# One software pipeline over pairs of tiles in place of block-by-block phases, with four or five QR pair steps in each of fourteen attention steps

## The diff under test

The three blocks become one pipeline of 24 attention steps (3 blocks x 8 tiles). A pair of tiles goes through layer norm, modulation, fc1, gelu and fc2 a few steps behind its attention, while later tiles, and tiles of the next block, are in attention. fc1 works on 256 columns instead of 512. The rotation runs by pairs inside the steps. The QR chain stands in the first 14 attention steps: three steps at the start, then five per step in steps 0 to 4, four in steps 5 to 9, five in steps 10 to 13, in three groups per step (for instance two, one, two). The exponentials use one pair of PSUM banks, in steps 3 to 7. ScalarE applies the layer norm instead of VectorE; VectorE weights block 0's heads instead of GpSimd. Below are the schedule, TensorE's list, VectorE's list for block 0, and of ScalarE the layer norm, gelu and the list behind block 0; `chain(n)` works the next n QR steps on the engine that calls it.

```diff
-CH_STATS, CH_APPLY = 1, 1
-CH_L0 = [(1, 1, 1), (1, 1, 1), (1, 1, 1), (1, 1, 1), (1, 1, 1), (1, 1, 1), (1, 1, 1), (1, 1, 1),
-         (1, 0, 1), (1, 0, 1), (1, 0, 1)]
-CH_L1 = 2
-EXPM = 5 + SQUARINGS
-EXPM_AT = [(), (), (), (), (0, 1), (2, 3), (4, 5), (6, 7), (8,), (9,), ()]
-
-
-def share(steps, i, places):
-
-    return steps * (i + 1) // places - steps * i // places
+ROW2 = R + 2
+KN = NB * HT
+TILES = NB * T
+STEPS = TILES + 4
+CH_START = 3
+CH_AT = [(2, 1, 2)] * 5 + [(1, 2, 1)] * 5 + [(2, 2, 1)] * 4
+PIVOTS_AT = next(s for s in range(len(CH_AT)) if CH_START + sum(map(sum, CH_AT[:s + 1])) >= PAIR_STEPS)
+SQUARE_SETS = 2 * SQUARINGS - 1
+EXPM_SETS = 5 + SQUARE_SETS
+EXPM_AT = [(), (), (), (0, 1), (2, 3, 4), (5, 6, 7), (8, 9, 10), (11, 12, 13)]
+
+
+def lagged(pairs, in_first, later):
+    at = [None] * STEPS
+    for k in pairs:
+        at[2 * k + (in_first if k < HT else later)] = k
+    return at
+
+
+XC_AT = lagged(range(KN), 4, 3)
+FC1_AT = lagged(range(KN), 5, 4)
+FC2_AT = lagged(range(KN), 6, 5)
+QKV_AT = lagged(range(1, KN), -2, -1)
...
+            chain(CH_START)
+            pe.wait_ge(silu_done, 1)
+            modulation(0)
+            transpose_a(0)
+            project_qkv(0)
+            transpose_a(1)
+
+            for s in range(T):
+                k = s // 2
+                a_ch, b_ch, c_ch = CH_AT[s]
+                if s % 2 == 0 and k + 1 < HT:
+                    project_qkv(k + 1)
+                if FC2_AT[s] is not None:
+                    fc2(FC2_AT[s], (0,))
+                chain(a_ch)
+                if FC1_AT[s] is not None:
+                    fc1(FC1_AT[s], 0, MC)
+                if FC2_AT[s] is not None:
+                    fc2(FC2_AT[s], (1,))
+                sum_products(s)
+                chain(b_ch)
+                if s == 0:
+                    rotation_generators()
+                if 1 <= s < NB:
+                    modulation(s)
+                if XC_AT[s] is not None:
+                    transpose_c(XC_AT[s])
+                expm_here = EXPM_AT[s]
+                for e in expm_here[0:1]:
+                    expm(e)
+                if s >= 2:
+                    o_transpose(s - 2)
+                for e in expm_here[1:2]:
+                    expm(e)
+                if s >= 2:
+                    project(s - 2)
+                if s % 2 == 1 and k + 2 < HT:
+                    transpose_a(k + 2)
+                if s == T - 1:
+                    transpose_a(HT)
+                for e in expm_here[2:]:
+                    expm(e)
+                chain(c_ch)
+                if s == T - 1:
+                    project_qkv(HT)
+
+            for s in range(T, TILES):
+                k = s // 2
+                a_ch, b_ch, c_ch = CH_AT[s] if s < len(CH_AT) else (0, 0, 0)
+                first = s < T + 2
+                if s % 2 == 0:
+                    if FC1_AT[s] is not None:
+                        fc1(FC1_AT[s], 0, 2)
+                    chain(a_ch)
+                    if s > T:
+                        probs_transpose(s - 1)
+                    if FC2_AT[s] is not None:
+                        fc2(FC2_AT[s], (0,))
+                    if first:
+                        o_transpose(s - 2)
+                    if s > T:
+                        values(s - 1)
+                    qk_transpose(k)
+                    if FC2_AT[s] is not None:
+                        fc2(FC2_AT[s], (1,))
+                    chain(b_ch)
+                    if FC1_AT[s] is not None:
+                        fc1(FC1_AT[s], 2, MC)
+                    if k + 1 >= 2 * HT and k + 1 < KN:
+                        rot_transpose(k + 1)
+                    if first:
+                        project(s - 2)
+                    if s > T:
+                        o_transpose(s - 1)
+                    if k + 1 >= 2 * HT and k + 1 < KN:
+                        rot_project(k + 1)
+                    if s > T:
+                        project(s - 1)
+                    if k + 1 >= 2 * HT and k + 1 < KN:
+                        rot_turn(k + 1)
+                    chain(c_ch)
+                    scores(s)
+                    if k + 1 >= 2 * HT and k + 1 < KN:
+                        rot_back(k + 1)
+                    if XC_AT[s] is not None:
+                        transpose_c(XC_AT[s])
+                else:
+                    if first:
+                        o_transpose(s - 2)
+                    if FC2_AT[s] is not None:
+                        fc2(FC2_AT[s], (0,))
+                    chain(a_ch)
+                    if first:
+                        project(s - 2)
+                        transpose_a(k + 1)
+                        fc1(FC1_AT[s], 0, 2)
+                    probs_transpose(s - 1)
+                    if FC2_AT[s] is not None:
+                        fc2(FC2_AT[s], (1,))
+                    if k + 1 < KN and not first:
+                        transpose_a(k + 1)
+                    if FC1_AT[s] is not None and not first:
+                        fc1(FC1_AT[s], 0, 2)
+                    values(s - 1)
+                    if k + 1 < KN:
+                        project_qkv(k + 1)
+                    chain(b_ch)
+                    scores(s)
+                    if FC1_AT[s] is not None:
+                        fc1(FC1_AT[s], 2, MC)
+                    o_transpose(s - 1)
+                    if XC_AT[s] is not None:
+                        transpose_c(XC_AT[s])
+                    project(s - 1)
+                    chain(c_ch)
+
+            last = TILES - 1
+            fc1(KN - 2, 0, 2)
+            probs_transpose(last)
+            fc1(KN - 2, 2, 3)
+            values(last)
+            fc1(KN - 2, 3, MC)
+            o_transpose(last)
+            project(last)
+            fc2(KN - 2, (0, 1))
+            transpose_c(KN - 1)
+            fc1(KN - 1, 0, MC)
+            fc2(KN - 1, (0, 1))
 
...
+            for s in range(T):
+                k = s // 2
+                a_ch, b_ch, c_ch = CH_AT[s]
+                if s >= 2:
+                    weigh_heads(s - 2)
+                if XC_AT[s] is not None:
+                    stats_c(XC_AT[s])
+                if s >= 1:
+                    sum_probs(s - 1)
+                chain(a_ch)
+                if FC2_AT[s] is not None:
+                    gate2(FC2_AT[s], (0, 1))
+                shift_scores(s)
+                chain(b_ch)
+                if 1 <= s < NB:
+                    modulation(s)
+                if s == NB - 1:
+                    generators()
+                if XC_AT[s] is not None:
+                    modulate_c(XC_AT[s])
+                expm_here = EXPM_AT[s]
+                for e in expm_here[0:2]:
+                    expm(e)
+                if s >= 2:
+                    gate1(s - 2)
+                if s % 2 == 1 and k + 2 < HT:
+                    modulate_a(k + 2)
+                if s == T - 2:
+                    stats_a(HT)
+                if s == T - 1:
+                    modulate_a(HT)
+                for e in expm_here[2:]:
+                    expm(e)
+                chain(c_ch)
...
+            def apply(k, stat, ready, done):
+                a.wait_ge(stat, k + 1)
+                t0 = 2 * (k % HT)
+                link(a.mul(nm[:, t0:t0 + 2], mv[:, t0:t0 + 2, 0], -1.0))
+                a.wait_ge(ready, k + 1)
+                for t in pair_tiles(k):
+                    ins = a.activation(nb[:, t:t + 1], nm[:, t:t + 1], ACT.Copy, scale=rstd[:, t:t + 1])
+                link(ins)
+                for t in pair_tiles(k):
+                    ins = a.activation(xn[:, t, :], x[:, t, :], ACT.Identity, bias=nb[:, t:t + 1], scale=rstd[:, t:t + 1])
+                ins.then_inc(done, 1)
...
+            def gelu(k, first, stop):
+                if k >= 2:
+                    a.wait_ge(m_ps, 2 * k - 2)
+                for m in range(first, stop):
+                    i = MC * k + m
+                    a.wait_ge(h_ps, i + 1)
                     rows = min(P, MLP - P * m)
-                    a.activation(hT[0:rows, m, HTOK * h:HTOK * (h + 1)], ps[0:rows, 4 + i % 2, :],
-                                 ACT.Gelu if n < 2 else ACT.Gelu_apprx_tanh).then_inc(gelu_done, 1)
+                    a.activation(hT[0:rows, k % 2, m, :], ps[0:rows, fc1_banks(k)[m % 2], 0:PT_],
+                                 ACT.Gelu if k < 2 * HT else ACT.Gelu_apprx_tanh).then_inc(gelu_done, 1)
...
+            for s in range(T, TILES):
+                k = s // 2
+                first = s < T + 2
+                if s % 2 == 0:
+                    if FC1_AT[s] is not None:
+                        gelu(FC1_AT[s], 0, 2)
+                    if s > T:
+                        probs_out(s - 1)
+                    if XC_AT[s] is not None:
+                        apply_c(XC_AT[s])
+                    if first:
+                        o_out(s - 2)
+                    qk_out(k)
+                    spread_keys(k)
```

(229 more changed lines are left out.)

1261 lines of the change are left out of this document (548 added, 713 removed).

## The program it belongs to

```python
# block 0: attention over the 16 heads of each token; block 1: attention over tokens, with
# normalised q and k; block 2: attention over tokens
def block(x, c):
    ada = silu(c) @ ada_w + ada_b
    shift_msa, scale_msa, gate_msa, shift_mlp, scale_mlp, gate_mlp = split(ada, 6)
    x = x + gate_msa * attention(modulate(layernorm(x), shift_msa, scale_msa))
    x = x + gate_mlp * mlp(modulate(layernorm(x), shift_mlp, scale_mlp))   # 144 -> 576 -> gelu -> 144
    return x
# rotation, before block 2
U, _ = qr(P)                       # P 144 x 64
R = expm(A)                        # A: one skew 64 x 64 matrix per sequence, from silu(cond) @ W.T + b
z = einsum('btn,nd->btd', x, U)
...
```

## Baseline

| what | value |
|---|---|
| median of 3 runs | 510.8 us (507.62 to 512.49) |
| profiled execution | 511.11 us, span 509.3 us |
| granted TensorE clock, mean | 0.786 of full |
| TensorE busy | 384.4 us, 75% of the span |
| VectorE busy | 308.9 us, 61% |
| GpSimd busy | 170.2 us, 33% |
| ScalarE busy | 117.4 us, 23% |
| chain that ended last | TensorE 53%, VectorE 30%, issue 6%, DMA 4%, ScalarE 4% |

### One profiled run, no edit

One profiled execution on the slowest core, in us unless ns is written; L12 is line 12 of the kernel. 1 busy time (PEld: TensorE's weight loads), 2 busy tenths in 40 slices (PEclk: granted clock), 3 DMA queues, 4 the chain that ended last, 5 costly groups with the idle time before them and its releaser, 6 DMA issues.

```text
span 509.3 us, 8382 instructions
## 1 busy us (share of the span) xinstructions
PE 384.4 (75%) x3153; PEld 259.8 (51%) x3153; DVE 308.9 (61%) x1124; ACT 117.4 (23%) x201; POOL 170.2 (33%) x175
## 2 busy tenths in 40 slices
PE   2988848537699757979785378896799767987797
PEld 2655537436588633348543145464449433455336
DVE  5494675773677664577858977998311354565411
ACT  1021100001023311200026433321231204763130
POOL 4279485908464626001237000001103014052103
PEclk9989777766799966985597555555799867999899
DMA  8970550104101110000520000000000000000001
GB/s 195 239 171 0 98 103 11 13 0 89 24 9 14 14 14 0 1 0 1 135 58 0 0 1 2 1 2 0 2 0 1 1 1 0 1 3 2 0 1 46
DMA packets 30472, 15.98 MB, mean 31 GB/s; under 512 B 22232, under 2 KB 29152, under 8 KB 30352
## 3 DMA queue, kind: packets, MB, share of 16 engines
q1 hardware_dynamic: 29644, 14.01, 13.5%
q10 hardware_dynamic: 788, 1.44, 1.2%
HBM read 13.62 MB, written 1.81 MB: 30 GB/s over the span
## 4 chain that ended last, share of the span: by engine, by line
PE 53%; DVE 30%; issue 6%; DMA 4%; ACT 4%; SPq 2%; POOL 1%; POOLq 0%; DVEq 0%; ACTq 0%
PE ps L293 10%; PE ps L294 9%; PE ps L530 7%; PE ps L387 6%; PE ps L676 5%; PE ps L306 4%; PE ps L442 3%; PE ps L558 2%; DVE fcol L742 2%; DVE xmT L882 2%; DVE RD L760 2%; DMA o_scratch<-xn 2%; PE ps L545 2%; DMA vexp<-ada_w_dram 2%; DVE rowmax L970 2%
## 5 line engine op out<-in xcount | busy, mean ns | idle before, releaser
L1292 POOL TENSOR_TENSOR x<-x,delta 128x144 f32<-128x144 f32 x48 | 23.5, 489 | 178.9 <-DVE delta L1015 92.0
L1337 POOL TENSOR_TENSOR hT<-qkv 128x2304 f32<-128x2304 f32 x8 | 44.1, 5513 | 4.9 <-ACT qkv L1170 4.9
L293 PE MATMUL ps<-xmT,w 128*128 128x512 f32 (+1 forms) x60 | 35.4, 675 | 9.7 <-DVE xmT L882 9.7
L530 PE MATMUL ps<-hT,ident 128*128 128x256 f32 x144 | 42.0, 458 | 0.0
L676 PE MATMUL ps<-w,hT 128*128 128x144 f32 (+1 forms) x240 | 39.8, 332 | 0.0
L1371 POOL COPY vexp<-qkv 32x144 f32<-32x144 f32 x64 | 24.0, 374 | 43.5 <-ACT qkv L1170 39.8
L970 DVE TENSOR_REDUCE rowmax<-ps 128x16 f32<-128x512 f32 (+1 forms) x24 | 14.4, 601 | 39.1 <-PE ps L530 24.1
L676 PEld LDWEIGHTS ps<-w,hT 128*128 128x128 f32 (+1 forms) x240 | 36.8, 225 | 2.3 <-issue 1.6
L530 PEld LDWEIGHTS ps<-hT,ident 128*128 128x128 f32 x144 | 33.7, 240 | 6.4
L306 PE MATMUL ps<-M,ident 64*64 64x64 f32 (+31 forms) x128 | 18.9, 276 | 23.9 <-DVE M L745 23.6
L306 PEld LDWEIGHTS ps<-M,ident 64*64 64x64 f32 x128 | 14.8, 197 | 38.8 <-DVE M L745 35.6
(11 more groups left out here) (165 smaller groups left out, 796.7 us busy)
## 6 DMA issues: line engine op xcount, KB each, us to landing
gates<-g_scratch SPq DMA_DIRECT2D x12, 288.0 KB, 5.7
kexp<-rot_w_dram SPq DMA_DIRECT2D x1, 2560.0 KB, 24.5
vexp<-ada_w_dram SPq DMA_DIRECT2D x3, 540.0 KB, 12.8
w<-fc_w_dram SPq DMA_DIRECT2D x2, 432.0 KB, 5.7
w<-fc_w_dram SPq DMA_DIRECT2D x2, 360.0 KB, 8.1
wq<-qkv_w_dram SPq DMA_DIRECT2D x2, 324.0 KB, 5.2
x<-x_in_dram SPq DMA_DIRECT2D x2, 288.0 KB, 7.6
o_scratch<-xn SPq DMA_DIRECT2D x32, 18.0 KB
```

The costliest lines, as they stand in the source:

```text
L293: pe.matmul(dst, lhs(0, k0), rhs(0, k0), start=True, stop=False)
L530: mm = pe.matmul(ps[:, t % 2, 0:HEADS * HEADS], ident[:, :], prod_slot[t % 2][:, d * HEADS * HEADS:(d + 1) * HEADS * HEADS], start=d == 0, ...
L1337: g.tensor_tensor(prod_slot[t % 2].rearrange("p (d h k) -> p d h k", d=DH, h=HEADS), q_.unsqueeze(3).to_broadcast([P, DH, HEADS, HEADS]), ...
```

## Expected

The prediction built on TensorE, keeping nearly all its work while MLP products fill phase borders, against longer QR waits. Stages of 32, 176, 126, 115 and 20 us gave 469 us; it predicted 470 us, range 432 to 518.

## Timing with the edit

New time over old: 1.241, so slower.

| | before | after |
|---|---|---|
| median of 4 runs | 511.6 us (507.6 to 513.2) | 633.9 us (633.1 to 635.0) |
| span of the profiled execution | 509.3 us | 631.3 us |
| mean granted clock | 0.786 | 0.778 |

The ratio is 1.241, with a 95% interval of 1.233 to 1.248: the change makes the kernel 24% slower, outside the predicted range and on the other side.

What follows compares the result with a forecast made beforehand.

Steps and rivals of the forecast that it cites:

- idle time at phase borders: TensorE's idle time between attention, layer norm and MLP: 60 to 75 us counted as removable, filled by MLP products.
- The sum by stages: Whole kernel: start 32 us, block 0 176, six steps with QR 126, ten without 115, end 20; together 469 us.
- ten free steps: The ten attention steps behind the last QR step: 11.5 us each, 115 us in all.
- the tail: What follows the last attention step, to the kernel's end: 20 us.
- The start: The stretch ahead of block 0's eight attention steps: 32 us.
- Layer norm off VectorE: Layer-norm application leaves VectorE; listed without a size of its own.
- The added cost: QR pair steps in groups: TensorE sits out 23 second members at 2.9 us, 67 us, 32 more than before.
- Table loads: ScalarE alternating Exp with Gelu: some thirty loads of 1.28 us each, mostly hidden.
- The stated way to a slower kernel: TensorE at low clock through all 14 QR steps, 24 or 28 us each: about 527 us; slower overall had chance 0.23.

## Afterwards

### Why the prediction was wrong

**The main cause.** The kernel took 633.9 us instead of about 511 mainly because the pipeline over pairs hands a tile from engine to engine in closed loops, while each engine works one fixed list in order. With 60 of the 64 QR pair steps left out of both kernels, the old one took 429.5 and the new one 522.8 us: 93 of the 123 us are there without the QR chain. There TensorE idled 67 us more than in the old kernel, and was busy 26 us more, 23 of them in fc1. In block 2 of the new kernel, where no QR step is left, a pair of tiles takes 34 us with or without the QR steps, and the chain of waits is a single loop through TensorE, VectorE, GpSimd and ScalarE. With one set of handovers out of that loop (layer norm on VectorE again) the pair took about 30 us. The old kernel did rotation and block 2 in 117 us (from the first transpose of the rotation at 392.8 to the end at 509.3), 29 us per pair, with all its phases. That such loops make up all of the 93 us is not shown: undoing two handovers took back 42 of them, and 51 stay open.

**Idle time as something to fill.** The forecast took 60 to 75 us of idle time at phase borders as removable. TensorE's idle time rose by 97 us instead, from 125 to 222 us. An idle stretch can be filled only if the work meant for it is ready when the engine's list reaches it; in the pair of block 2 that was followed, it was the next link of the same loop. That four tiles per layer-norm half and 512 columns per fc1 product had let an engine run on while another caught up is argued: no run put them back.

**The sum by stages.** This is the step that failed. The forecast gave block 0's eight steps 22 us each, the six steps with QR behind it 21, then 11.5 each for ten free steps and 20 for the tail. Measured: 28.1, 29.4, and 180 us for the ten steps and the tail instead of 135. The start took 50 us instead of 32. How the figures were reached was not stated, but the runs show what they lack. In nine of the free steps TensorE was busy for 102.8 us, or 11.4 per step: 11.5 leaves nothing for its waits, and the steps took 15.7. With 60 of the 64 QR pair steps left out, the steps of block 0 and the six behind it took 21.3 and 21.5 us: 22 and 21 are what they cost with next to no QR in them.

**Layer norm off VectorE.** The forecast counted this as relief. VectorE was not what bound the step: it is busy 47% of the span after the change. Moving the layer norm put three short ScalarE stages and their handovers in the loop, twice per pair. With it on VectorE again the kernel took 610.6 us, 23 less, and TensorE's wait for normalised tiles fell from 37.4 to 5.2 us. Other waits grew as much, so its idle time stayed (222 and 224 us); what fell is its busy time, by 24 us, at a higher granted clock. So it is in one pair of block 2: of 4.0 us gained, 3.1 are busy time of the same products, at a granted clock of 1.00 instead of 0.90. The Trainium skill, page "Perfetto Trace Analysis", section "Optimizing Scalar/DVE Operations", says that work may be moved from VectorE to ScalarE if VectorE is saturated; here it was not, and the move cost time.

**The border of blocks 0 and 1.** The forecast did not see it. Block 0's heads go to memory and back between being weighted and being transposed; the old kernel left two steps for it, the new one none, and TensorE waited 16.6 and 14.8 us. With the last two tiles' heads weighted one step earlier both waits vanished, but the time fell by only 11 us, to 623.1; 7.6 us came back as a wait for the q and k norm, the rest as longer waits elsewhere.

**QR.** The added cost was nearly right: 32 us were expected, from 67 us of waits in the pair steps against 35. TensorE's waits there rose by 45 us, to 81, and with 60 of the 64 steps left out of both kernels the gap between them was 29 us smaller. It is the sum by stages that has no room for it.

**Table loads.** Some thirty were expected, mostly hidden, and that was right: there are 31. With gelu replaced by the identity, 21 of them (27 us) fell away and the kernel took 625.9 us, 8 less. The Trainium skill, page "ScalarE: Activation LUTs", section "Table sets: the hidden batching unit", advises to batch calls by table set; the trace shows 13 loads ahead of exp and 13 ahead of gelu where the old kernel had 3 and 3. Those ahead of exp mostly pass while ScalarE would wait for its input anyway; those ahead of gelu start only when fc1's product is there, and three of them lie on the chain that ended last.

**The clock.** The stated way to a slower kernel was a low clock through the QR steps. It was priced at 24 us a step in block 0 and 28 behind it, 527 us in all. The granted clock was 0.77 in block 0's steps and 0.66 in the six behind them, much as in those stretches of the old kernel (0.78 and 0.67), and over the whole span 0.778 against 0.786, so it is no main cause by itself. But it adds to what a wait costs. In the pair of block 2, behind a wait of 3.76 us, two fc1 products of 256 columns take 0.85 us at a granted clock of 0.50; later in the pair two take 0.43 at 1.00. In the old kernel's last MLP two of 512 columns take 0.86 at 1.00, the same per column, so fc1's rise from 68.7 to 99.9 us does not come from the narrower products by themselves. With the layer norm back on VectorE the same products of the whole kernel took 385.2 us of busy time instead of 409.5, at a mean clock of 0.811. No run changed the clock by itself.

**What stays open.** With layer norm on VectorE, the heads early and few QR steps, the kernel took 480.7 us, still 51 above the old one without those steps. Its waits for gelu's output (18.9 us), for fc2's single bank to be read (15.1) and for modulated tiles (23.6) name handovers of the same kind, but none of these was tried alone. A part of the 51 us may be new: six of VectorE's layer-norm instructions in that run took 0.7 to 6.1 us and ended only with a product of GpSimd's; what that cost was not tried. fc1 with 512 columns, or layer norm over four tiles, was not tried in the pipeline either. One guess was refuted: with the residual adds moved behind GpSimd's next products, the products started 12 to 27 us earlier and the kernel took 638.0 us, so it had cost nothing that they stood behind a wait of 220 us in all.

### What to carry to other kernels

Before phases are merged into one pipeline, walk one loop: from a tile's use of a buffer or list slot, through every engine, back to the next use, and add up the durations. If that sum exceeds the busiest engine's time per tile, expect the pipeline to run nearer the sum: in block 2 it was 34 us per pair, with TensorE busy for 24. Fewer handovers shortened it here, to about 30; more lag or more buffers were not tried. A long wait, even of 220 us in total, need not cost anything: ask first whether the work behind it is what another engine waits for.

### What was not expected of the hardware

The instruction on VectorE that applies the layer norm to a tile (128 x 144) took 353 ns on average in the old kernel and 577 ns when put back in the new one. The medians are both 348 ns: three of the 48 make the difference, with 1.46, 5.11 and 5.41 us. In each of them GpSimd was at work on a product over 128 x 2304, and each ended 0.10 us after that product did. Here the first row is GpSimd's product, which ends at 36.98; the second is two of the three instructions, which end at 37.08 (start, us, what):

```profile
31.60 5.38 POOL L1565 TENSOR_TENSOR qk_t<-qkv 128x2304 f32<-128x2304 f32 x1
```

```profile
30.29 6.79 DVE L974 TENSOR_SCALAR xn<-x,mv,rstd 128x144 f32<-128x144 f32 x2
```

With few QR steps and the heads early as well, six of the 48 overlapped such a product; they took 0.72 to 6.09 us and again ended within 0.10 us behind it. Beside GpSimd's short power (128 x 2 or 128 x 4) it took 0.32 to 0.37 us, as without.

GpSimd's power for two columns took 708 ns against 1046 ns for four, so halving the tile group raised its total from 12.6 to 17.0 us.
